# Two graph layers with routed experts: weight fetches on SyncE, 16 registers ahead, and a new plan of the streams

### What is the reference?

```python
x = x + gnn0(layernorm(x), adj)   # (adj @ x) W1 + b1 (128 -> 512), RMS norm, silu, W2 (512 -> 128)
x = x + ffn0(layernorm(x))        # 8 experts, top 2 by logits, 128 -> 512 -> 128, gelu
x = x + gnn1(layernorm(x), adj)   # Xp = x W_a; A = Xp Xp^T, scaled, leaky, masked by adj, softmax; att @ x; elu
x = x + ffn1(layernorm(x))        # 16 experts, top 2, 128 -> 256 -> 128, relu; layernorm of the sum, gamma, beta
```

### Which lines change?

The W1 fetch of each expert tile moves from ScalarE's queue to a stream of its own on SyncE. Each engine loads the expert numbers of up to 16 tiles into registers at a time, two tiles ahead of their use (it was 8, at their first use). All planned times are new: the clocks of the stages, and the lags of the steps in a stage. The routing waits for the gate's result with a semaphore wait of its own. The arithmetic is the same.

```diff
@@ class MlpLayer
-    lag = dict(load=-1.0, stats=0.08, meanvar=0.25, var_eps=0.30, neg_mean=1.22, xln=1.47, adj_turn=1.13, adjT=1.27,
+    lag = dict(load=-1.49, stats=0.09, meanvar=0.12, var_eps=0.28, neg_mean=1.2, xln=1.69, adj_turn=0.99, adjT=1.36,
...
-    POW = 0.05
+    POW = 0.4
@@ class Route
             yield clock[next(step)]
+            if k == 0:
+                dve.wait_ge(self.gate.gate_done, chunk.layer.base + (first + T) // 2)
@@ class Experts
-    def expert_of(self, engine, eng, chunk, m):
-
-        at = (engine, chunk.number, m // 8)
-        if at not in self.windows:
-            if m == 0:
-                eng.wait_ge(self.route.expert_done, chunk.number + 1)
-            first = m // 8 * 8
-            self.windows[at] = self.nc.values_load_multi_w_load_instructions(
-                self.route.expert[0:1, chunk.number, first:min(first + 8, chunk.NT)], engines=(engine,), min_val=0,
...
-        return self.windows[at][m % 8]
+    def load_experts(self, engine, eng, chunk, m):
+
+        if m == 0:
+            eng.wait_ge(self.route.expert_done, chunk.number + 1)
+        self.windows[engine, chunk.number, m] = self.nc.values_load_multi_w_load_instructions(
+            self.route.expert[0:1, chunk.number, m:min(m + 16, chunk.NT)], engines=(engine,), min_val=0,
...
+    def load_ahead(self, engine, eng, chunk, m):
+
+        if m % 16 == 0 and m < chunk.NT:
+            self.load_experts(engine, eng, chunk, m)
@@ tensor (and alike in scalar and vector)
+            self.load_ahead(mybir.EngineType.PE, pe, chunk, m + 2)
@@ the fetch
-    def fetch_W1(self, act, layer, n, e):
-
-        w = n % self.W1_RING
-        if n >= self.W1_RING:
-            act.wait_ge(self.hid_summed, n - self.W1_RING + 1)
-        act.dma_start(self.W1[:, w, 0:layer.F], layer.W1[bass.ds(e * P, P), :]).then_inc(self.W1_in[w], 16)
+    def sync_W1(self, sp, chunk, clock):
+
+        layer = chunk.layer
+        for m in range(chunk.NT):
+            n = chunk.base + m
+            w = n % self.W1_RING
+            yield clock[max(0, m - self.W1_RING + 2.5)]
+            self.load_ahead(mybir.EngineType.SP, sp, chunk, m)
+            e = self.expert_of(mybir.EngineType.SP, chunk, m)
+            if n >= self.W1_RING:
+                sp.wait_ge(self.hid_summed, n - self.W1_RING + 1)
+            sp.dma_start(self.W1[:, w, 0:layer.F], layer.W1[bass.ds(e * P, P), :]).then_inc(self.W1_in[w], 16)
@@ scalar
-            if m + R < NT:
-                e = self.expert_of(mybir.EngineType.Activation, act, chunk, m + R)
-                self.fetch_W1(act, layer, base + m + R, e)
@@ class Plan: clocks (start, time of a step)
-        self.mlp = Clock(-4.0, (33, 6.9), (7, 4.5))
+MLP = (-1.23, 6.63, 2.35)
-        tiles = {b0: (234.0, 2.0), b1: (332.0, 2.0), b2: (556.0, 2.0), d0: (672.0, 2.2), d1: (796.0, 1.3),
-                 d2: (874.0, 1.25), d3: (926.0, 1.25)}
+TILES = ((260.11, 2.05), (356.25, 1.93), (569.68, 2.15), (694.56, 1.98), (810.21, 1.64), (1011.13, 1.58),
+         (1072.44, 1.48))
-        self.gather = {b0: Clock(342.0, (10, 5.2)), b1: Clock(440.0, (10, 6.0)), b2: Clock(674.0, (12, 7.0))}
+GATHER = ((391.26, 4.7), (454.37, 5.95), (694.98, 7.06))
-        self.attention = [Clock(428.0, (10, 6.4), (11, 5.8), (5, 4.5)), Clock(700.0, (13, 7.2), (5, 5.0))]
+ATTENTION = ((433.94, 6.43, 6.41, 4.85), (727.54, 7.5, 7.33, 3.58))
-        self.last = {d0: Clock(880.0, (14, 5.2)), d1: Clock(932.0, (14, 5.2)), d2: Clock(984.0, (10, 5.2)),
-                     d3: Clock(1016.0, (10, 5.2))}
+LAST = ((1008.82, 5.98), (1064.08, 4.94), (1113.23, 5.15), (1141.39, 3.63))
@@ SyncE's block
                   *[experts.sync_load(sp, k, plan.experts[k.number]) for k in chunks],
+                  *[experts.sync_W1(sp, k, plan.experts[k.number]) for k in chunks],
                   *[experts.sync_store(sp, k, plan.experts[k.number]) for k in chunks],
```

More of the change, by code:

```diff
@@ L270 @@
 class MlpLayer:
-    lag = dict(load=-1.0, stats=0.08, meanvar=0.25, var_eps=0.30, neg_mean=1.22, xln=1.47, adj_turn=1.13, adjT=1.27,
[L276 to L279, removed]
-    POW = 0.05
+    lag = dict(load=-1.49, stats=0.09, meanvar=0.12, var_eps=0.28, neg_mean=1.2, xln=1.69, adj_turn=0.99, adjT=1.36,
+               agg=2.1, aggT=2.19, quad=2.65, prod=2.72, hid_ps0=2.79, ss=2.89, sumsq=3.04, x_b2=3.27, hid_ps1=3.11,
+               spread=2.79, rms=3.22, hid0=3.47, hid1=3.45, silu0=3.72, silu1=3.72, out=4.38, x=4.63,
+               gate_stats=4.76, gate_meanvar=4.94, gate_var_eps=5.07, gate_neg_mean=5.23, gate_xln=5.5,
+               gate_turn=5.51, gate_xT=5.58, gate_sum=5.94, logits=6.24)
+    POW = 0.4
     POW_OF = dict(x=1, rms=3, gate=5)
@@ L637, with __init__ @@
 class Route:
-    def __init__(self, sem, sb, c, chunks):
-        self.c = c
+    def __init__(self, sem, sb, c, gate, chunks):
+        self.c, self.gate = c, gate
         TE = max(k.T * k.layer.E for k in chunks)
@@ L883, in __init__, with expert_of @@
         self.last_of = [max(n for n, (load, _) in enumerate(self.place) if load == k) for k in range(q)]
-    def expert_of(self, engine, eng, chunk, m):
-        at = (engine, chunk.number, m // 8)
-        if at not in self.windows:
-            if m == 0:
-                eng.wait_ge(self.route.expert_done, chunk.number + 1)
-            first = m // 8 * 8
-            self.windows[at] = self.nc.values_load_multi_w_load_instructions(
-                self.route.expert[0:1, chunk.number, first:min(first + 8, chunk.NT)], engines=(engine,), min_val=0,
-                max_val=chunk.layer.E - 1,
-                skip_runtime_bounds_check_because="the route clamps every expert to 0 .. E - 1")[1]
-        return self.windows[at][m % 8]
+    def load_experts(self, engine, eng, chunk, m):
[3 more added lines that the diff above has]
+            self.route.expert[0:1, chunk.number, m:min(m + 16, chunk.NT)], engines=(engine,), min_val=0,
+            max_val=chunk.layer.E - 1,
+            skip_runtime_bounds_check_because="the route clamps every expert to 0 .. E - 1")[1]
+    def load_ahead(self, engine, eng, chunk, m):
+        if m % 16 == 0 and m < chunk.NT:
+            self.load_experts(engine, eng, chunk, m)
+    def expert_of(self, engine, chunk, m):
+        return self.windows[engine, chunk.number, m // 16 * 16][m % 16]
     def row(self, n):
@@ L971, in tensor @@
                 self.tensor_hidden(pe, layer, base + m)
+            self.load_ahead(mybir.EngineType.PE, pe, chunk, m + 2)
             if m >= 1:
-                e = self.expert_of(mybir.EngineType.PE, pe, chunk, m - 1)
+                e = self.expert_of(mybir.EngineType.PE, chunk, m - 1)
                 self.tensor_project(pe, layer, base + m - 1, e)
@@ L992, in scalar @@
         layer, base, NT = chunk.layer, chunk.base, chunk.NT
[L993 to L996, removed]
+        for m in range(-2, NT):
+            yield clock[m + 2]
+            if m == -2:
                 act.wait_ge(layer.experts_in[1], 16)
+            self.load_ahead(mybir.EngineType.Activation, act, chunk, m + 2)
             if m >= 0:
                 n = base + m
-                e = self.expert_of(mybir.EngineType.Activation, act, chunk, m)
+                e = self.expert_of(mybir.EngineType.Activation, chunk, m)
                 act.wait_ge(self.hid_summed, n + 1)
@@ L1008, in scalar @@
                 op.then_inc(self.hidT_done, 1)
-            if m >= -2 and m + 2 < NT and not layer.gelu:
+            if m + 2 < NT and not layer.gelu:
                 self.copy_xT(act, act.copy, base + m + 2)
-            if m + R < NT:
-                e = self.expert_of(mybir.EngineType.Activation, act, chunk, m + R)
-                self.fetch_W1(act, layer, base + m + R, e)
     def vector(self, dve, chunk, clock):
@@ L1020, in vector @@
                 dve.wait_ge(layer.experts_in[2], 16)
+            self.load_ahead(mybir.EngineType.DVE, dve, chunk, m + 2)
             if m >= 1:
                 n = base + m - 1
-                e = self.expert_of(mybir.EngineType.DVE, dve, chunk, m - 1)
+                e = self.expert_of(mybir.EngineType.DVE, chunk, m - 1)
                 dve.wait_ge(self.y_summed, n + 1)
@@ L1051 @@
 class Combine:
-    lag = dict(sum0=0.10, sum1=0.30, stats=0.50, meanvar=0.66, var_eps=0.78, powers=0.88, neg_mean=1.15, xln=1.25)
+    lag = dict(sum0=-0.07, sum1=0.37, stats=-0.61, meanvar=0.59, var_eps=0.83, powers=1.19, neg_mean=1.22, xln=1.39)
     RING = 4
@@ L1163 @@
 class Attention:
[L1168 to L1173, removed]
+    lag = dict(adj_load=-0.48, turn=0.43, xT=0.7, xp=1.01, xpT=0.87, A=1.18, squares=1.16, positive=1.34, leaky=1.53,
+               penalty=1.81, spread=2.05, score=2.05, masked=1.81, neg_max=2.34, exp=2.49, e_turn=2.82, inv_sum=3.03,
+               eT=2.95, out=3.6, h=3.57, h_exp=3.74, t=3.86, x=3.89, gate_stats=3.27, gate_meanvar=4.29,
+               gate_var_eps=4.42, gate_neg_mean=4.7, gate_xln=4.75, gate_turn=5.01, gate_xT=5.07, gate_sum=5.4,
```

(46 more changed lines are left out.)

### Where does the old version spend its time?

One profiled execution on the slowest core, in us unless ns is written; L12 is line 12 of the kernel. 1 busy time (PEld: TensorE's weight loads), 2 busy tenths in 40 slices (PEclk: granted clock), 3 DMA queues, 4 the chain that ended last, 5 costly groups with the idle time before them and its releaser, 6 DMA issues.

```text
span 1321.5 us, 26758 instructions
## 1 busy us (share of the span) xinstructions
PE 998.5 (76%) x6619; PEld 878.4 (66%) x6619; DVE 693.1 (52%) x2834; ACT 674.9 (51%) x2079; POOL 643.9 (49%) x665
## 2 busy tenths in 40 slices
PE   3999999899989976777688987677768877677200
PEld 3888788789978864565588876666666766566200
DVE  3778878533225438878624313466653314544655
ACT  1555555455546646666545544576745544544311
POOL 1232288875755227611065656442106453645775
PEclk9999999989999999769799998889979988878655
DMA  4655345268877632211266766443227655666322
GB/s 128 222 177 183 87 145 138 83 190 229 237 213 204 188 104 74 58 36 44 68 183 187 217 184 175 113 120 103 78 85 210 195 169 152 184 166 167 102 68 56
DMA packets 216242, 189.03 MB, mean 143 GB/s; under 512 B 32288, under 2 KB 184864, under 8 KB 215968
## 3 DMA queue, kind: packets, MB, share of 16 engines
q1 hardware_dynamic: 151184, 90.02, 23.5%
q10 hardware_dynamic: 48528, 63.72, 17.4%
q0 software_dynamic: 16384, 33.59, 8.8%
HBM read 130.82 MB, written 56.43 MB: 142 GB/s over the span
## 4 chain that ended last, share of the span: by engine, by line
PE 44%; issue 17%; DVE 12%; POOL 11%; ACT 7%; ACTq 5%; DMA 2%; DVEq 0%; SPq 0%; POOLq 0%
PE bank L955 18%; PE bank L947 14%; POOL l_y L1552 5%; POOL a_powers L377 3%; ACTq L983 2%; PE bank L937 2%; PE bank L1348 2%; PE bank L1322 2%; POOL x_rows L1047 2%; DVE a_hid L503 2%; ACTq L892 2%; ACT e_hidT L1005 2%; PE bank L1329 1%; PE bank L211 1%; DVE g_neg_mean L256 1%
## 5 line engine op out<-in xcount | busy, mean ns | idle before, releaser
L947 PE MATMUL bank<-e_xT,e_W 128*128 128x128 f32 x1944 | 297.5, 292 | 5.7 <-DMA e_W<-in_L_ffn_W 2.1
L947 PEld LDWEIGHTS bank<-e_xT,e_W 128*128 128x128 f32 x1944 | 268.4, 207 | 9.0 <-ACT e_xT L989 3.2
L1005 ACT ACTIVATE e_hidT<-bank,b_b 128x128 f32<-128x128 f32 x596 | 170.2, 369 | 150.5 <-PE bank L947 146.3
L955 PE MATMUL bank<-d_W,e_hidT 128*128 x752 | 148.6, 327 | 61.0 <-ACT e_xT L989 28.4
L955 PE MATMUL bank<-b_W,e_hidT 128*128 x1192 | 175.0, 291 | 19.1 <-issue 10.0
L1005 ACT ACTIVATE e_hidT<-bank,d_b 128x128 f32<-128x128 f32 x376 | 117.7, 363 | 115.2 <-PE bank L947 90.0
L955 PEld LDWEIGHTS bank<-d_W,e_hidT 128*128 128x128 f32 x752 | 115.3, 219 | 86.1 <-issue 84.8
L955 PEld LDWEIGHTS bank<-b_W,e_hidT 128*128 128x128 f32 x1192 | 148.5, 196 | 33.4 <-issue 26.9
L1028 DVE TENSOR_TENSOR e_y<-bank,d_b 128x128 f32<-128x128 f32 x188 | 54.6, 291 | 216.4 <-PE bank L955 209.9
L1047 POOL DMA_INDIRECT x_rows<-kept,d_slot x128 | 124.4, 972 | 73.6 <-issue 37.9
L1028 DVE TENSOR_TENSOR e_y<-bank,b_b 128x128 f32<-128x128 f32 x149 | 43.5, 292 | 219.6 <-PE bank L955 217.9
(11 more groups left out here) (175 smaller groups left out, 1892.1 us busy)
## 6 DMA issues: line engine op xcount, KB each, us to landing
e_W<-in_L_ffn_W ACTq DMA_DIRECT2D x149, 256.0 KB
e_W<-in_L_ffn_w ACTq DMA_DIRECT2D x188, 128.0 KB
e_x<-x_rows SPq DMA_DIRECT2D x165, 128.0 KB
y_rows<-e_y SPq DMA_DIRECT2D x165, 128.0 KB
x_rows<-kept SPq DMA_DIRECT2D x22, 512.0 KB, 4.6
a_adj<-in_adj SPq DMA_DIRECT2D x32, 256.0 KB, 3.0
c_adj<-in_adj SPq DMA_DIRECT2D x32, 256.0 KB, 2.8
xs<-in_x SPq DMA_DIRECT2D x32, 128.0 KB, 4.2
```

The source lines that it names most:

```text
L947: mm = pe.matmul(self.hidT_ps[n % 2][:, P * k:P * k + P], self.W1[:, w, P * k:P * k + P], self.xT[:, n % 2], start=True, stop=True)
L955: mm = pe.matmul(self.tile_ps[n % 2][:, 256:256 + D], self.hidT[:, n % 2, P * k:P * k + P], layer.W2[:, bass.ds(e * (layer.K * D) + k * D, ...
L1005: op = act.activation(self.hidT[:, n % 2, P * k:P * k + P], self.hidT_ps[n % 2][:, P * k:P * k + P], ACT.Gelu if layer.gelu else ACT.Relu, ...
```

### How fast was the old version?

| what | value |
|---|---|
| time, median of 3 (lowest, highest) | 1315.65 us (1312.16, 1318.35) |
| profiled execution: its own time / its span | 1323.19 us / 1321.5 us |
| mean granted TensorE clock | 0.892 |
| TensorE matmul busy | 998.5 us, 76% |
| VectorE / ScalarE / GpSimd busy | 693.1 / 674.9 / 643.9 us |
| bytes moved | 189.03 MB |

### What was expected?

TensorE was taken to set the pace for most of the kernel and GpSimd in the tail. Tail, fetches, and order with registers summed as 1315.65 - 35 - 35 - 30 = 1215 us, between 1160 and 1270.

### Did it help?

Change in run time: -6.9%.

The changed kernel takes 1225.7 us (median of 4 runs, 1222.14 to 1227.1) beside 1316.12 us in the same comparison: a ratio of 0.9312, interval 0.9282 to 0.9342, 90 us less. These shares are a little large: the profiled execution of the kernel before (1323.19 us) was slower than each of its four timed runs (1312.16 to 1318.35), and that of the changed kernel (1222.14) was its fastest.

A forecast was written before the change was run, and what follows sets the result against it.

The forecast's parts named there:

- the tail: Behind the last experts: planning the last two chunks' gathers earlier leaves about 24, a tail of 45 us; 35 us off.
- order and registers: Whole kernel: longer register loads, half as many, and an order closer to what engines do close "issue" gaps; 30 us off.
- The term for the fetches: ScalarE's queue: 337 weight fetches, 124 us of its time, mostly go on SyncE; TensorE otherwise waits in part; 35 us off.
- TensorE's work: Whole kernel, under the order and registers term: TensorE's own work of 999 us stays.
- The way to slower: Expert stages: SyncE's in-order queue starves TensorE of weights, 0.3 us more per tile, 101 us, near 1350 us; slower 0.09.

### Why was the prediction right, and where it was not?

**The total.** The forecast was 1215 us, between 1160 and 1270; measured were 1225.7. Of the 100 us taken off, 90 came. The terms for the tail and for order and registers were 65 us together, and the new plan alone gave 66. The term for the fetches was 35 us, and fetches and registers on top of the plan gave 24. So the total was near, but one premise under it failed (that TensorE's work stays), and the tail's size came out by two errors that cancelled.

**The main cause** is the new plan of the streams, the order in which each engine gets its instructions. With the plan alone, fetches and registers left as they were, the kernel took 0.9497 of the time, 66 us less; with everything but the plan it took 0.9894, 14 us less. (Each of the two also had the wait of the routing on the gate, so the second bounds what that wait can give.)

**The tail.** The forecast took 35 us off because the last two chunks' gathers are planned earlier. The tail behind the last expert matmul went from 90.1 to 58.1 us, 32 less: the size was right, partly by luck. Two steps to it were wrong. First, the forecast left 24 gathers and a tail of 45 us, and there were 33 gathers and 58 us; it also started from a stretch of 81.5 us that was cut behind the true beginning of the tail. So it had the tail before 9 us and the tail after 13 us too short, and the two errors nearly cancelled. Second, the clocks of the last two chunks were named as the reason, and putting them back alone lengthened the tail by only 10 us. With the lags of the last step and all four of its clocks put back the tail was 83.3 us again, 48 gathers left in it, and the time 29 us longer. GpSimd's queue holds a power of the variance between the gathers, and it waits for VectorE there: 66.6 us in total before, 18.6 after, 43.5 with the last step put back (us in total, times, longest):

```profile
POOL l_rstd L1563 <- DVE l_var_eps L1618: 66.6, 11, 21.9
```

```profile
POOL l_rstd L1575 <- DVE l_var_eps L1630: 18.6, 5, 4.6
```

A gather behind such a wait in the same queue starts after it, however early its clock is. The wait doesn't set the tail alone: with the plan alone it was 39.5 us and the tail still 56.9, but there the last expert stretch took 242.7 us instead of 220.6, and so GpSimd had more time under it. How much of the last step's 29 us is its lags and how much the clocks of the first two chunks was not separated.

**The fetches.** The forecast took off 35 us for 337 issues moved from ScalarE to SyncE. Under the old plan fetches and registers together gave 14 us (5 to 23), under the new one 24 (0.9497 against 0.9312), and the fetches alone 29 (0.9531 against 0.9312, each interval about 0.006 or less to either side). So the term was too large for the old plan and near for the new one. The share that ScalarE's queue had in the chain, 5% or 66 us, was not the price: with the new plan and the fetches still on ScalarE its share was 6%, and the fetches were worth 29 us. The Trainium skill says in "DMA: Bandwidth & Descriptors", section "Issuing engines are not separate DMA queues", that issuing from several engines saves only the sequencer's time, since all transfers run on the same 16 DMA engines. The traces fit that: an issue is 340 ns on ScalarE and 333 to 350 on SyncE, the bytes are 189.03 MB in both, and so what moved is the time of the issues.

**TensorE's work.** The forecast said that its 999 us stay. They did not: busy time fell to 955.8 us for the same 6619 matmuls, 43 of the 101 us between the two profiles, as the mean granted clock rose from 0.892 to 0.915. The rise is clear of the spread of the runs: 0.907 to 0.915 in the changed kernel's four, 0.891 to 0.902 in fourteen of the kernel before. This is the step that failed. The rise comes with the plan: with the plan alone the four runs have 0.908 to 0.918 and the busy time was 972.6 us, with all but the plan 0.888 to 0.901 and 979.9 us. In the profile with only fetches and registers changed, 16.6 of the 22.5 us gained in the last expert stretch were matmul time at a higher granted clock (0.88 to 0.94), and 5.9 were idle time. Busy time is thus no floor when part of it runs at the lower of the two levels, 1.2 GHz instead of 2.4. In "TensorE: Matmul & The Clock Gate", section "What's actually happening", the Trainium skill says that the throttled state is the default and that activity releases it. The traces fit that, with less idle TensorE (56.7 us instead of 62.6) and a higher clock in the same order of work. That the pauses were what lowered the clock is an inference from this and was not tried by itself.

**Order and registers.** The forecast was 30 us. The plan gave 66 us alone, of which the tail is 33 in its profile (90.1 to 56.9), so some 33 us ahead of the tail: right in size. Much of this hangs on the order inside the stages. With only the lags of the graph layers and the combination put back, the time rose by 42 us; in the profile the rest of the second graph layer went from 160.5 back to 183.7 us, and the first stage (up to the first expert matmul) from 256.0 to 271.8, which is 9 us worse than the kernel before: lags and clocks belong together. The forecast expected half as many, longer register loads to close gaps. No gain was measured for them: with the new plan and the fetches on ScalarE, loads of 8 numbers gave 0.9497 and loads of 16 ahead 0.9531, with overlapping intervals; with the fetches on SyncE they were not varied alone. Half as many loads are no less work: ScalarE's 43 loads of up to 8 numbers take 65.4 us of its queue in all, its 24 loads of up to 16 take 64.7.

**The way to slower.** The forecast feared that SyncE's one in-order queue would starve TensorE. It did not show. TensorE's waits for fetched weights were 3.0 us in the kernel before, and the changed kernel has none. It has another wait on a DMA that the kernel before did not show, TensorE's turn of the next x tile waiting for that tile's load:

```profile
  DMA e_x<-x_rows: 15.4, 4
```

These are two waits, counted once for the weight load and once for the matmul behind it, so about 7.5 us of idle TensorE. The fetches on SyncE are not its cause: with them put back on ScalarE, and the rest as changed, it was 15.1 us. With the new plan in the kernel before it was 2.7 us; what makes the difference was not tried.

### What carries over to other kernels?

Where the order of instructions is fixed ahead and engines wait for each other's small results, the order can be worth more than the engine that issues a DMA: here 66 us against 14 to 29. Time offsets inside a stage and the places of the stages are one plan: new clocks with old offsets in the graph layers and the combination lost 42 of the 90 us. For a tail, count what the last engine still has in its queue when the others are done (52 gathers before, 33 after), and look for waits that stand in front of that work in the same queue. Don't take TensorE's busy time for a floor while its granted clock is below full speed: here it fell by 43 us for the same matmuls.

### What did the runs show of the hardware?

With 337 DMA issues moved off ScalarE, TensorE's granted clock in the last expert stretch was higher, and its busy time for about the same matmuls lower. This is one profile of each kernel, but all eight agree: with the fetches on ScalarE the clock was 0.88 (before), 0.89 (fetches put back) and 0.90 (plan alone), with the fetches on SyncE 0.91 to 0.94 in five kernels, the one with the old plan among them. The busy time was 175.8 to 188.4 us in the three, and 167.1 to 171.8 in the five. It is a reading of this stretch alone: over the whole kernel, moving fetches and registers under the old plan left the clock at 0.888 to 0.901 in four runs, against 0.891 to 0.902.

Loading up to 8 expert numbers into registers held ScalarE's queue for 1.76 us (median of 43), and up to 16 for 3.43 us (median of 24), beside 0.34 us for a DMA issue. The kernel before, ScalarE at such a load: first the chain (start us, us, what), then ScalarE's next instruction in order of time, with the idle time before it.

```profile
1131.02 0.27 ACT e_xT L989
1131.29 1.81 ACTq L892
```

```profile
1133.82 0.63 ACT L1005 ACTIVATE e_hidT<-bank,d_b 128x128 f32<-128x128 f32 x2 [2.53 <-issue]
...
1134.84 0.37 PE L955 MATMUL bank<-d_W,e_hidT 128*128 x1 [2.05 <-ACT e_xT L989]
```

The load of up to 8 numbers held the chain for 1.81 us (L892 is its line), ScalarE was idle for 2.53 us, and TensorE for 2.05 us behind it, while an expert tile in the same stretch takes 1.42 us (projections start at 1130.11 and 1131.53).
